# Self-attention over four head groups: the end of a group done inside the next group's first steps

## The diff under test

The list of steps now comes in three forms: for the first group, for the two middle ones (in a loop) and for the last. All but the last issue the next group's first score ahead and end with step 15 of their last batch; the turn of the last unit, the product of the last head and the four outputs are done in steps 0 to 4 of the next group's first batch, where every other batch has them too. The projections q2 and q3 of a group's last batch move from steps 16 and 17 back to 12 and 14. The split of the output weights moves from steps 0 to 3 of a group's first batch to steps 8 to 11, behind the outputs of the group before, which still use the old weights. Counts of waits and the order of banks follow from that. Lines that only pass the new name of the form on are left out.

```diff
@@ -45,15 +45,12 @@
 
 
 
-def side_work(b, last):
+def side_work(b, first, last):
     plan = {6: ["k"], 7: ["v"], 8: ["q0"], 10: ["q1"], 11: ["vt"], 12: ["q2"], 14: ["q3"]}
-    if b == BATCH - 1:
-        if last:
-            plan = {}
-        else:
-            plan[16], plan[17] = plan.pop(12), plan.pop(14)
-        plan[18] = ["y0", "y1", "y2", "y3"]
-    if b > 0:
+    if b == BATCH - 1 and last:
+        plan = {18: ["y0", "y1", "y2", "y3"]}
+    if b > 0 or not first:
+
         plan[2], plan[3], plan[4] = ["y0"], ["y1"], ["y2", "y3"]
     return plan
 
@@ -67,25 +64,27 @@
                + [(("first_s", u), (3, 9 + u // 2)) for u in range(16)])
 
 
-def attention_steps(last):
+def attention_steps(first, last):
+
+
 
     ops = []
     for b in range(BATCH):
-        plan = side_work(b, last)
-        for s in range(UNITS + (3 if b == BATCH - 1 else 0)):
+        plan = side_work(b, first, last)
+        for s in range(UNITS + (3 if b == BATCH - 1 and last else 0)):
             start = [op for op, at in START_CROSS if at == (b, s)] if last else []
             ops += start[0:1]
             score, done = b * UNITS + s + 1, b * UNITS + s - 1
             if s < UNITS and score < BATCH * UNITS + (not last):
                 ops.append(("score", score))
-            if b == 0 and s < QPG:
-                ops.append(("split_out", s))
+            if b == 0 and UNITS // 2 <= s < UNITS // 2 + QPG:
+                ops.append(("split_out", s - UNITS // 2))
             if b == BATCH - 1 and s < NPROJ and not last:
                 ops.append(("split_in", s))
             ops += [("chain", c, (b + 1) % BATCH) for c in plan.get(s, []) if c[0] != "y"]
-            if s <= UNITS + 1 and done >= TOK_TILES and done % TOK_TILES == 0:
+            if s <= UNITS + 1 and done % TOK_TILES == 0 and (done >= TOK_TILES or not first):
                 ops.append(("pv", done // TOK_TILES - 1))
-            if s <= UNITS and done >= 0:
+            if s <= UNITS and (done >= 0 or not first):
                 ops.append(("turn", done))
             ops += [("out", int(c[1]), b if s > UNITS else b - 1) for c in plan.get(s, []) if c[0] == "y"]
             ops += start[1:]
@@ -104,22 +103,32 @@
     return op[0] == "turn" or (op[0] == "chain" and op[1] == "vt")
 
 
-STEPS = {last: attention_steps(last) for last in (False, True)}
-N_CHAIN = sum(map(is_chain, STEPS[False]))
-N_TURN = sum(map(is_turn, STEPS[False]))
+FIRST, MIDDLE, LAST = (True, False), (False, False), (False, True)
+STEPS = {place: attention_steps(*place) for place in (FIRST, MIDDLE, LAST)}
+N_CHAIN = sum(map(is_chain, STEPS[MIDDLE]))
+N_TURN = sum(map(is_turn, STEPS[MIDDLE]))
 N_UNIT, N_HEAD, N_QKV, N_SPLIT = BATCH * UNITS, BATCH * QPG, BATCH * NPROJ, NPROJ + QPG
 assert N_CHAIN % 2 == 0 and N_TURN % 2 == 0 and N_HEAD % 2 == 0
 
 
-def walk(last):
-
-
-    c = t = k = 0
-    for op in STEPS[last]:
+def walk(place):
+
+
+    c, t, k = (TOK_TILES, 1, 0) if place == FIRST else (0, 0, 0)
+    for op in STEPS[place]:
         yield op, c, t, k
         c += is_chain(op)
         t += is_turn(op)
         k += is_chain(op) and op[0] == "chain"
+
+
+def chains_done(g, c):
+
+    return NPROJ - TOK_TILES + N_CHAIN * g + c + 1
+
+
+def turns_done(g, t):
+    return N_TURN * g + t + 1
...
@@ -1020,14 +1028,14 @@
                         scores(u)
                     elif op[0] == "turn":
                         pe.wait_ge(s_pn, N_UNIT * g + op[1] + 1)
-                        pe.wait_ge(s_te, N_TURN * g + t + 1)
+                        pe.wait_ge(s_te, turns_done(g, t) - 1)
                         for j in range(op[1] % TOK_TILES + 1):
                             ins = turned(pe, ps[:, T_BANK + (1 + t) % 2, j * P:(j + 1) * P],
                                                probs[:, op[1] % 4, j * P:(j + 1) * P], ident[:, :])
                         ins.then_inc(s_t, 1)
                     elif op[0] == "pv":
                         b, h = op[1] // QPG, op[1] % QPG
-                        pe.wait_ge(s_te, N_TURN * g + t + 2)
+                        pe.wait_ge(s_te, turns_done(g, t))
 
                         for j in reversed(range(TOK_TILES)):
                             ins = pe.matmul(ps[:, O_BANK + h % 2, j * P:], v_s[:, b % 2, j, :], pt[:, j, j * P:],
...
@@ -1037,10 +1045,10 @@
                         i, b = op[1:]
                         if i == 0:
                             pe.wait_ge(s_al, N_HEAD * g + QPG * (b + 1))
-                            pe.wait_ge(s_wl, N_SPLIT * g + N_SPLIT)
-                            if last and b == BATCH - 1:
+                            pe.wait_ge(s_wl, N_SPLIT * g + (N_SPLIT if b >= 0 else 0))
+                            if place == LAST and b == BATCH - 1:
                                 pe.wait_ge(s_xmax, XG * TOK_TILES)
-                        chain_taken(g, last, c)
+                        chain_taken(g, place, c)
                         toks = slice(i * P, (i + 1) * P)
                         products(pe, ps[:, G_BANK + c % 2, :],
                                  [(a[:, h, toks], w[:, h, :])
...
-            with pe.Fori(0, GROUPS - 1) as g:
-                group(g, False)
-            group(GROUPS - 1, True)
+            group(0, FIRST)
+            with pe.Fori(1, GROUPS - 1) as g:
+                group(g, MIDDLE)
+            group(GROUPS - 1, LAST)
...
                         if op[1] == 0:
                             act.wait_ge(s_w, 32 * g + 32)
-                            act.wait_ge(s_g, NPROJ + N_CHAIN * g)
+                            act.wait_ge(s_g, chains_done(g, TOK_TILES - 1))
                         act.copy(woh[:, op[1], :], wo_raw[:, op[1], :]).then_inc(s_wh, 1)
...
             base = count.n
-            with dve.Fori(0, GROUPS - 1) as g:
-                used = group(g, False, N_UNIT * g + base)
+            used = group(0, FIRST, base)
             assert used == N_UNIT
-            used = group(GROUPS - 1, True, N_UNIT * (GROUPS - 1) + base)
+            with dve.Fori(1, GROUPS - 1) as g:
+                used = group(g, MIDDLE, N_UNIT * g + base)
+            assert used == N_UNIT
+            used = group(GROUPS - 1, LAST, N_UNIT * (GROUPS - 1) + base)
```

More of the change, by code:

```diff
@@ L967, in _, with chain_taken @@
             pe.wait_ge(s_q, 2)
-            turn_v(0)
+            turn_v(1)
             pe.wait_ge(s_q, 3)
             scores(0)
-            def chain_taken(g, last, c):
-                if c < 2:
+            def chain_taken(g, place, c):
+                before = [(op, k) for op, n, t, k in walk(place) if is_chain(op) and n == c - 2]
+                if not before:
                     pe.wait_ge(s_q, N_QKV * g + NPROJ)
[L976 to L980, removed]
+                elif before[0][0][0] == "out":
+                    i, b = before[0][0][1:]
+                    pe.wait_ge(s_res, TILES * g + b * TOK_TILES + i + 2)
                 else:
-                    pe.wait_ge(s_q, N_QKV * g + NPROJ + before[1] + 1)
+                    pe.wait_ge(s_q, N_QKV * g + NPROJ + before[0][1] + 1)
             def turn_first(kind, which, item, n):
@@ L998, in turn_first, with group @@
                 ins.then_inc({"k": s_kt, "q": s_qt, "m": s_mt}[kind], 1)
-            def group(g, last):
-                for op, c, t, k in walk(last):
+            def group(g, place):
+                for op, c, t, k in walk(place):
                     if op[0] == "first_t":
@@ L1321, in _ @@
             act.wait_ge(s_t, 1)
-            act.copy(v_s[:, 0, :, :], ps[:, T_BANK, :].rearrange("p (j d) -> p j d", j=TOK_TILES)).then_inc(s_te, 1)
+            act.copy(v_s[:, 0, :, :], ps[:, T_BANK + 1, :].rearrange("p (j d) -> p j d", j=TOK_TILES)).then_inc(s_te, 1)
             exponentials(0, 0)
@@ L1346, in group @@
                         i = op[1] % TOK_TILES
-                        act.wait_ge(s_t, N_TURN * g + t + 2)
+                        act.wait_ge(s_t, turns_done(g, t))
                         act.copy(pt[:, 0:i + 1, i * P:(i + 1) * P],
@@ L1354, in group @@
                     elif op[0] == "chain" and is_chain(op):
-                        act.wait_ge(s_g, NPROJ + N_CHAIN * g + c + 1)
+                        act.wait_ge(s_g, chains_done(g, c))
                         take(piece_of(op[1]), op[2], c % 2).then_inc(s_q, 1)
                     elif op[0] == "chain":
-                        act.wait_ge(s_t, N_TURN * g + t + 2)
+                        act.wait_ge(s_t, turns_done(g, t))
                         act.copy(v_s[:, op[2] % 2, :, :],
@@ L1361, in group @@
                            .then_inc(s_te, 1)
-            with act.Fori(0, GROUPS - 1) as g:
-                group(g, False)
-            group(GROUPS - 1, True)
+            group(0, FIRST)
+            with act.Fori(1, GROUPS - 1) as g:
+                group(g, MIDDLE)
+            group(GROUPS - 1, LAST)
             take_turned("m", 0, 0, 1)
@@ L1552, in maximum, with group @@
```

(8 more changed lines are left out.)

## The computation

```python
def _L0_attn_ref(x, weight_qkv, weight_proj):
    B, S, HID = (1, 1024, 512)
    NH, NKV, D = (16, 4, 128)
    QPG = NH // NKV
    GROUP = (QPG + 2) * D
    b, s, _ = x.shape
    qkv = jnp.einsum('bsh,ph->bsp', x, weight_qkv).reshape(b, s, NKV, GROUP)
    q = qkv[..., :QPG * D].reshape(b, s, NKV, QPG, D)
    k = qkv[..., QPG * D:(QPG + 1) * D]
    v = qkv[..., (QPG + 1) * D:]
    scores = jnp.einsum('bsgqd,btgd->bgqst', q, k) * (1.0 / jnp.sqrt(jnp.float32(D)))
    causal = jnp.tril(jnp.ones((s, s), dtype=bool))
    scores = jnp.where(causal, scores, jnp.finfo(scores.dtype).min)
    attn = jax.nn.softmax(scores, axis=-1)
    out = jnp.einsum('bgqst,btgd->bsgqd', attn, v).reshape(b, s, NH * D)
    return jnp.einsum('bse,he->bsh', out, weight_proj)
...
x = x + _L0_attn_ref(_layernorm(x, axis=-1), L0_attn_weight_qkv, L0_attn_weight_proj)
x = x + _L0_xattn_ref(_layernorm(x, axis=-1), ctx_512, ctx_512)
x = x + _L0_ffn_ref(_layernorm(x, axis=-1), ...)
```

## The kernel as it stood

| What | Before |
|---|---|
| median of 3 runs | 1985.29 us (1980.48 to 1990.18) |
| the profiled execution, its own time | 1985.93 us |
| its span | 1984.0 us |
| mean granted TensorE clock | 0.97 |
| busy in the span: TensorE, VectorE, ScalarE | 1861.6, 1063.4, 965.8 us |

### Profiler output for the unedited kernel

One profiled execution on the slowest core, in us unless ns is written; L12 is line 12 of the kernel. 1 busy time (PEld: TensorE's weight loads), 2 busy tenths in 40 slices (PEclk: granted clock), 3 DMA queues, 4 the chain that ended last, 5 costly groups with the idle time before them and its releaser, 6 DMA issues. The chain is left out here.

```text
span 1984.0 us, 28687 instructions
## 1 busy us (share of the span) xinstructions
PE 1861.6 (94%) x9769; PEld 1315.2 (66%) x9769; DVE 1063.4 (54%) x2125; ACT 965.8 (49%) x1789; POOL 283.6 (14%) x783
## 2 busy tenths in 40 slices
PE   6999989999899989998999999999999699999998
PEld 4677667776677767765544434344398599999997
DVE  7433433343433433354767867778654126667765
ACT  3443433443434434333667766677642125666641
POOL 1000000000000000042143343433112300000024
PEclk9999999999899999999999999999989799999999
DMA  3000010000000000000000060000011227888746
GB/s 138 33 1 1 22 34 1 1 1 23 33 1 1 22 1 1 1 12 0 1 6 1 1 222 36 0 0 1 1 46 72 109 91 252 292 289 283 270 149 206
DMA packets 73393, 131.63 MB, mean 66 GB/s; under 512 B 4513, under 2 KB 35233, under 8 KB 73249
## 3 DMA queue, kind: packets, MB, share of 16 engines
q1 hardware_dynamic: 68128, 113.01, 16.6%
q0 software_dynamic: 5120, 16.78, 2.6%
HBM read 96.75 MB, written 33.03 MB: 65 GB/s over the span
## 5 line engine op out<-in xcount | busy, mean ns | idle before, releaser
L1551 DVE TENSOR_REDUCE xmax<-ps 128x1 f32<-128x512 f32 x512 | 331.1, 683 | 116.0 <-PE ps L1112 107.4
L1377 ACT ACTIVATE xp<-ps 128x1024 f32<-128x1024 f32 x256 | 263.4, 1031 | 103.3 <-PE ps L1123 101.5
L1310 ACT ACTIVATE probs<-ps,nmax 128x128 f32<-128x128 f32 (+3 forms) x256 | 135.2, 528 | 314.1 <-DVE nmax L1524 313.2
L1524 DVE TENSOR_REDUCE nmax<-ps 128x1 f32<-128x128 f32 (+3 forms) x256 | 126.1, 493 | 237.5 <-PE ps L954 231.7
L1112 PE MATMUL ps<-k,q 64*128 64x512 f32 x496 | 215.5, 474 | 5.4 <-DVE xmax L1551 4.9
L954 PE MATMUL ps<-k_t,q_t 128*128 128x128 f32 (+3 forms) x512 | 199.8, 474 | 0.0
L1112 PEld LDWEIGHTS ps<-k,q 64*128 64x128 f32 x496 | 85.7, 185 | 170.9 <-DVE xmax L1551 136.9
L1123 PE MATMUL ps<-q3m,k 64*128 64x512 f32 x512 | 180.2, 448 | 0.0
L149 PE MATMUL ps<-ident,probs 128*128 128x128 f32 x704 | 126.9, 285 | 44.7 <-DVE probs L1532 29.7
L1033 PE MATMUL ps<-pt,v_s 128*128 128x128 f32 (+3 forms) x512 | 159.6, 457 | 2.7 <-ACT pt L1348 2.5
L149 PEld LDWEIGHTS ps<-ident,probs 128*128 128x128 f32 x704 | 89.0, 145 | 103.5 <-issue 68.3
(11 more groups left out here) (179 smaller groups left out, 3356.8 us busy)
## 6 DMA issues: line engine op xcount, KB each, us to landing
w_raw<-in_w_t SPq DMA_DIRECT2D x56, 704.0 KB, 6.1
w_raw<-in_w_t SPq DMA_DIRECT2D x28, 768.0 KB, 5.9
rows_x<-w_raw SPq DMA_DIRECT2D x1, 9984.0 KB, 30.3
mixed<-rows_x SPq DMA_DIRECT2D x39, 256.0 KB, 4.5
rows_y<-y_s SPq DMA_DIRECT2D x39, 256.0 KB, 5.6
w_raw<-in_w_qkv_t SPq DMA_DIRECT2D x4, 1536.0 KB, 6.7
res<-in_x SPq DMA_DIRECT2D x4, 1024.0 KB, 12.3
w_raw<-in_w_proj_t SPq DMA_DIRECT2D x4, 1024.0 KB, 5.2
```

The lines of the kernel that those rows point to most:

```text
L1310: act.activation(probs[:, u % 4, 0:w], ps[:, S_BANK + u % 2, 0:w], ACT.Exp, bias=nmax[:, u % 4:u % 4 + 1], accum_out=rsum[:, u % 4:u % 4 + ...
L1377: act.activation(xp[:, kv % 2, 2 * pair:2 * pair + 2, t, :], ps[:, XST + 2 * (t % 2):XST + 2 * (t % 2) + 2, :], ACT.Exp, scale=X_SCALE).th ...
L1524: dve.tensor_reduce(nmax[:, u % 4:u % 4 + 1], ps[:, S_BANK + u % 2, 0:w], AX_X, ALU.max, negate=True).then_inc(s_max, 1)
L1551: dve.tensor_reduce(xmax[:, slot, i, h:h + 1], ps[:, bank + u % 2, :], AX_X, ALU.max, negate=True).then_inc(s_xmax, 1)
```

## Timing with the edit

The edit saved 1.7% of the run time.

The kernel after the change took 1953.19 us, the median of 9 runs (1947.43 to 1957.66), where the kernel before took 1985.24 us in 10 runs beside them (1980.48 to 1992.22). The ratio is 0.9832, with a 95% interval of 0.9813 to 0.9851: faster by 1.7%. The forecast was 1959.5 us; the median lies at the low edge of its range of 1952 to 1968 us, and the ratio times the time before, 0.9832 x 1985.29 = 1951.9 us, just under it.

What follows compares the result with a forecast made beforehand. The prediction took TensorE to bound the self-attention. Idle time 14.8, low clock 8.5 and first-output waits 4.5 made 27.8 us; less 2 us for the jump and left-over waits, 1985.3 - 25.8 = 1959.5 us, 8 in 10 between 1952 and 1968.

Steps and rivals of the forecast that it cites:

- main cause: Self-attention's three group boundaries: TensorE idles because a group's last units run with no filler; the change moves work around these waits.
- sum: At the three group boundaries, 14.8 + 8.5 + 4.5 = 27.8 us on the path.
- the waits on the weighed probabilities: Of 24.3 us, the three boundaries and the last group's tail hold most; after the change a boundary has nearly none.
- the head's low part: Before each boundary, the first output waits for the last head's low part: 1.5 us at the longest, 4.5 us in three.
- the group's last units: At each of three boundaries, TensorE repeatedly waits for the softmax of the unit before, with no filler beside it.
- The clock term: Lower granted clock in the three boundary stretches, priced on TensorE's busy time alone: 2.3 + 3.6 + 2.6 = 8.5 us.
- each 17 us stretch: One at each group boundary: TensorE busy 11.31, 12.14 and 12.79 us, mean granted clock 0.80, 0.70 and 0.80.
- The idle term: TensorE idle in the three boundary stretches, 5.69 + 4.86 + 4.21 = 14.8 us, plus 4.5 us before first outputs.
- left-over waits: Waits remaining after the change; together with the loop's jump, 2 us taken off the 27.8 us gain.
- The other side: New code stalls engines at every boundary: 27.8 us returns plus 3 x 2.35 us, about 1992 us; slower by over 0.5%: 0.03.

## Looking back

### Why the prediction was right in its main cause and short in its sum

The main cause of the outcome is the filled tail: a group's last unit, last head and outputs now run beside the next group's first units, so TensorE hardly stands any more and its clock no longer falls at the first and the third boundary. With the tail filled and the old split's load put back into the first steps, the stretches that hold the change (from the start to the first output, and around each of the three group boundaries some 117 us) were still 26.7 us shorter than before, of 31.6 us with the whole change; at the boundaries alone it is 26.7 of 28.4 us. The other way round, with the split of the output weights moved and the tail left as it was, they were 18.7 us shorter, and the filled tail added 12.9 us to that. The forecast named this cause, and the direction came as said. Two parts of the filled tail were not run alone: the projections q2 and q3 moved forward, and the first group written out.

- **What ended.** The forecast said that the waits on the weighed probabilities and on the head's low part would go and the clock would stay up. The waits fell from 24.3 to 6.1 us and from 6.3 to 1.9 us; at the first and third boundary the granted clock is 1.00. Right there; at the second boundary the clock still fell, to 0.80 in the 6 us around the loop's jump.
- **Where the waits stood.** The forecast laid them at the group's last units. At the first boundary of the kernel before, TensorE was idle for 2.8 us up to 270 us: 1.5 us for the last head's low part and only 1.0 us at the turn of the group's last unit. The 5.7 us of the 17 us behind that, two thirds of the boundary's idle time, came when the old group's outputs were done, at the turns of the next group's own first units (start and duration in us, engine, line, operation, and in brackets the idle time before it and what ended it):

```profile
268.63 1.07 PE L143 MATMUL ps<-woh,al 128*128 128x512 f32 x4
...
272.99 0.42 DVE L1524 TENSOR_REDUCE nmax<-ps 128x1 f32<-128x256 f32 x1 [2.56 <-issue]
...
273.94 0.33 PE L149 MATMUL ps<-ident,probs 128*128 128x128 f32 x1 [2.92 <-DVE probs L1532]
...
274.55 0.69 DVE L1504 TENSOR_TENSOR wol<-w_raw,woh 128x512 fp32r<-128x512 f32 x1 [0.75 <-ACT woh L1340]
...
278.91 0.55 PE L149 MATMUL ps<-ident,probs 128*128 128x128 f32 x3 [1.28 <-DVE probs L1532]
```

The change lays the outputs beside exactly these steps, so the cure held. But the same steps also carried the split of the output weights, a second cause that the forecast did not see.
- **The size of the sum is the step that failed.** The forecast put 27.8 us on the path: 14.8 + 4.5 us of idle time and 8.5 us of low clock. With the loop's jump taken out as well, the three boundaries took 319.2 us where they had taken 353.4 us, 34.2 us less: 22.3 us of idle time and 11.9 us of busy time. The clock term was short because the mean clock of each 17 us stretch had been weighed with TensorE's busy time in it, while the low clock (0.50 of full speed, its 1.2 GHz level) fell where TensorE worked and not where it stood, as two rows of the first boundary before the change show (start and end in us, length, busy time of TensorE, its weight loads, VectorE, ScalarE and GpSimd, then the granted clock):

```profile
272.00:273.00 1.00, 0.00 (x0) 0.00 (x0) 0.01 (x1) 0.00 (x0) 0.00 (x0) 1.00 0.00 0
275.00:276.00 1.00, 1.00 (x2) 0.00 (x0) 0.96 (x4) 0.25 (x1) 0.00 (x0) 0.50 0.00 0
```

The whole stretches by their lost clock, 17 x (0.20 + 0.30 + 0.20), are 11.9 us; that meets the sum, but not each boundary (3.4, 5.1 and 3.4 us against 3.6, 4.4 and 3.9 us measured). The idle term was short by 3.0 us, waits outside the stretches that had been added up.
- **The jump cost more than was taken off.** The forecast took off 2 us for the loop's jump and left-over waits. Writing the two middle groups out brought the second boundary from 111.9 to 106.4 us, so the jump alone cost 5.5 us. Before, the two boundaries with a jump took only about 1.3 us longer than the one without (118.3 and 118.2 against 117.0 us): TensorE waited there in any case. Its first wait behind a jump was 2.9 us at the first boundary, where it was 0.2 us at the third, but the next two were shorter, 0.3 and 1.3 us against 1.0 and 1.8 us. Once the waits were gone, the same jump stood on the path. The page "Runtime: NRT & Kernel Launch" of the Trainium skill, section "Instruction fetch mechanics", says that a taken branch to instructions outside the prefetched part must fetch them before execution goes on. The trace agrees as far as it goes: TensorE stood 1.8 and 2.3 us with no wait named, and had no such wait in the written-out form; in the 7 us from 462 us on, the DMA queues that bring in instructions moved 7 packets with the jump and 1 without. That the engines stood for these packets is not shown. At the first boundary the change took the jump away, as the first group is now written out; what part of the 11.5 us gained there is due to that, no run shows (the third, which had no jump back in either kernel, gained 10.6 us).
- **The split's place was left out.** The forecast gave no price to moving the output weights' split out of the first four steps. It is worth 3.2 us in the first group, where no output runs beside these steps (first output at 98.5 instead of 101.7 us, and at 101.7 us again with a second split, read by nobody, put back there). Moved alone, with the tail left empty, it shortened the stretches by 18.7 us (1965.12 us measured): the empty tail and the stretched chain were two causes of the same waits, and either cure takes most of what the other would. On top of the filled tail it is worth 4.9 us, of which 1.7 us lie at the boundaries. This is most of what the forecast fell short by: the filled tail with the old split's load still in place gave 26.7 us, and the forecast had 25.8 us for it. That these two are so close is in part luck, as the boundaries held more than forecast and the jump cost more, and the two errors pull opposite ways.
- **The other side** of the forecast, that starting the new code would stall every boundary, did not come: into the loop and out of it the boundaries took 106.7 and 106.4 us, against 106.4 us without a loop.

Together: 34.2 us from the boundaries and 3.2 us from the first group, less 5.5 us for the jump and 0.3 us left at the first boundary, are the 31.6 us of the two spans; the forecast had 25.8 us.

### What to carry to other kernels

When a stage runs a unit's dependent chain with nothing beside it, look at what else the chain's engines carry in just these steps: the same wait can have two cures, filler for the waiting engine or a shorter chain, and they do not add up (26.7 and 18.7 us alone, 31.6 us together). Price a low clock where it falls: here that was where TensorE worked, so the mean clock weighed with the busy time of a longer stretch came out too cheap (8.5 us forecast, 11.9 us measured). And when a wait is filled, ask what was hidden in it: here a loop's jump, 1.3 us before, cost 5.5 us once TensorE had no other reason to wait.

### What the runs showed of the hardware

In the kernel after, the jump back of the loop stopped TensorE twice, for 1.8 us at the jump and for 2.3 us again about 3 us later, and the granted clock fell to a mean of 0.80 in the 6 us around it.

Below the self-attention the program is the same in all these kernels, and yet its time differs between the five traces, from 1029.0 us (the split moved alone) to 1033.6 us (the kernel after). From the end of the last output's addition to the end, first the kernel after, then, in a fence of its own, the one without the jump:

```profile
918.80:1952.40 1033.60, 976.02 (x5765) 678.08 (x5765) 661.01 (x1067) 590.80 (x783) 246.05 (x690) 0.96 0.33 112
```

```profile
912.18:1942.00 1029.82, 972.10 (x5765) 675.60 (x5765) 660.51 (x1068) 590.68 (x783) 246.62 (x690) 0.97 0.33 112
```

The same 5765 matmuls were busy 3.9 us longer at a lower mean clock, and the idle time hardly differs (57.6 and 57.7 us). A difference of a few microseconds between two spans is therefore read better from marks inside the changed stage than from the ends. The page "TensorE: Matmul & The Clock Gate" of the Trainium skill, section "Part 1: The HAM clock gate", has the clock depend on how busy TensorE has been; the boundaries agree, since it fell only behind idle time there (to 0.70 to 0.80 before; after, to 0.80 behind the jump's stalls and not at all at the first and third), but why the later stage got more of the low clock in one run than in another is left open.
